# Another order of the work within a step of the second attention

### Which function is being tuned?

```python
def _L1_attn_ref(x, w_qkv, w_out):
    ...
    q, k, v = (qkv[:, :, 0], qkv[:, :, 1], qkv[:, :, 2])
    q = q / scale
    scores = jnp.einsum('bqhd,bkhd->bhqk', q, k)
    scores = jnp.where(causal_mask[None, None], scores, NEG)
    attn = jax.nn.softmax(scores, axis=-1)
    out = jnp.einsum('bhqk,bkhd->bqhd', attn, v).reshape(b, s, HIDDEN)
    return out @ w_out
...
x = x + _L1_attn_ref(_layernorm(x, axis=-1), L1_attn_w_qkv, L1_attn_w_out)
```

### Which lines change?

On each of three engines the instructions of one step stand in another order. TensorE: bank 0 and 1 are turned before the first scores, the second scores come after the projection, and the third scores after the weighting. ScalarE: the turned bank 1 is copied before the output bank, and exponential 1 comes after the copy of the next head's turned bank 0. VectorE: the first maximum precedes the reciprocal; the turned banks 1 and 2 are both subtracted before the second maximum, with the output's low part between them; the projected result is added between the second and the third maximum. The work itself and its sizes are the same.

```diff
--- before.py
+++ after.py
@@ -1663,23 +1663,31 @@
                 g = HALF * s + w
                 turning, scoring = not (last and v >= HALF), not (last and u >= HALF)
                 first = isinstance(s, int) and s == 0
-                for bank in range(3):
+                def turned(bank):
                     if turning:
                         if bank == 0:
                             pe.wait_ge(probs_ready, g + 2)
                         pe.wait_ge(turn_read, 3 * g + bank + 1)
                         turn(v, bank)
+
+                def scored(bank):
                     if scoring:
                         if bank == 0 and u == HALF:
                             pe.wait_ge(stacks_loaded, 16 * STACK_DMAS * (s + 1))
                         pe.wait_ge(exp_done, 3 * (g + LEAD - 1) + bank + 1)
                         scores(s, u, bank)
+
+                turned(0)
+                turned(1)
+                scored(0)
+                turned(2)
                 if w == 0 and not first:
                     pe.wait_ge(out_read, 2 * s)
                     project(s - 1, 0)
                 if w == 1 and not first:
                     pe.wait_ge(proj_read, 2 * s - 1)
                     project(s - 1, 1)
+                scored(1)
                 pe.wait_ge(turn_read, 3 * g + 3)
                 if w % GROUP == 0:
                     pe.wait_ge(values_placed, 2 * s + 1 + w // GROUP)
@@ -1689,6 +1697,7 @@
                 for k in range(BT):
                     done = weigh(w, k)
                 done.then_inc(weighed, 1)
+                scored(2)
 
             pe.wait_ge(stacks.first_loaded, 16 * STACK_DMAS)
             for u in range(LEAD):
@@ -1737,19 +1746,20 @@
                 v, u = w + 1, w + LEAD
                 turning, scoring = not (last and v >= HALF), not (last and u >= HALF)
                 first = isinstance(s, int) and s == 0
+                if turning:
+                    turned(s, v, 1)
                 if w == GROUP:
                     output_high(2 * s + 1)
                 if w == 0 and not first:
                     output_high(2 * s)
                 if turning:
-                    turned(s, v, 1)
                     turned(s, v, 2)
                 if scoring:
                     exps(s, u, 0)
-                    exps(s, u, 1)
                 if not (last and v + 1 >= HALF):
                     turned(s, v + 1, 0)
                 if scoring:
+                    exps(s, u, 1)
                     exps(s, u, 2)
 
             def output_high(n):
@@ -1821,25 +1831,26 @@
                 v, u = w + 1, w + LEAD
                 turning, scoring = not (last and v >= HALF), not (last and u >= HALF)
                 first = isinstance(s, int) and s == 0
+                if scoring:
+                    peak_of(s, u, 0)
                 if not (last and u > HALF):
                     invert(s, u - 1)
-                if scoring:
-                    peak_of(s, u, 0)
+                if turning:
+                    turned(s, v, 1)
                 if w == GROUP:
                     output_low(2 * s + 1)
                 if w == 0 and not first:
                     output_low(2 * s)
                 if turning:
-                    turned(s, v, 1)
+                    turned(s, v, 2)
                 if scoring:
                     peak_of(s, u, 1)
+                if w in (0, 1) and not first:
+                    add_projected(s - 1, w)
+                if scoring:
                     peak_of(s, u, 2)
-                if turning:
-                    turned(s, v, 2)
                 if not (last and v + 1 >= HALF):
                     turned(s, v + 1, 0)
-                if w in (0, 1) and not first:
-                    add_projected(s - 1, w)
                 if w == 2 and not first:
                     dve.wait_ge(weighed, HALF * s)
                     place(s, 1, 2 * s + 1)
```

### Where does the old version spend its time?

The page is one execution under the profiler, slowest core; times in us unless marked ns, Lnnn a source line. Parts: engine busy times, 40 slices in busy tenths (PEclk is TensorE's granted clock), DMA queues, the critical chain, the costliest instruction groups (busy, mean ns, idle before and its releaser), DMA issues. The chain is left out here.

```text
span 1575.6 us, 28728 instructions
## 1 busy us (share of the span) xinstructions
PE 1256.7 (80%) x8627; PEld 1105.0 (70%) x8659; DVE 1046.1 (66%) x2721; ACT 882.7 (56%) x2306; POOL 561.5 (36%) x814
## 2 busy tenths in 40 slices
PE   3799999999999999999519845678888886217993
PEld 2799989899999989898318744556667675116882
DVE  6576767677676767677474445478887886285444
ACT  5455656566565556555425525577887775325541
POOL 4122322323222313222036740265554441145772
PEclk8899999999999999999659985889999998558996
DMA  4000000000000000000502351765444401802335
GB/s 131 1 21 1 21 2 20 0 20 0 15 5 0 20 0 20 0 1 1 160 21 87 101 167 44 214 83 67 56 53 53 53 0 41 234 13 67 100 102 198
DMA packets 73275, 86.39 MB, mean 55 GB/s; under 512 B 6992, under 2 KB 65792, under 8 KB 73216
## 3 DMA queue, kind: packets, MB, share of 16 engines
q1 hardware_dynamic: 64000, 60.49, 16.7%
q0 software_dynamic: 9216, 25.18, 5.3%
HBM read 61.52 MB, written 24.12 MB: 54 GB/s over the span
## 5 line engine op out<-in xcount | busy, mean ns | idle before, releaser
L454 POOL TENSOR_TENSOR l0a_probs<-l0a_probs,a_inverse 128x128 f32<-128x128 f32 x64 | 25.7, 402 | 512.1 <-DVE a_inverse L761 512.1
L663 ACT ACTIVATE l0a_probs<-a_score,a_shift 128x128 f32<-128x128 f32 (+3 forms) x256 | 134.2, 526 | 69.9 <-DVE a_shift L756 63.9
L1723 ACT ACTIVATE a_probs<-a_score,a_shift 128x128 f32<-128x128 f32 (+3 forms) x256 | 134.7, 535 | 26.3 <-DVE a_shift L1795 25.2
L1812 DVE TENSOR_TENSOR a_pT_lo<-a_turn,a_pT_hi 128x384 fp32r<-128x384 f32 (+1 forms) x192 | 113.7, 594 | 47.6 <-ACT a_pT_hi L1734 47.6
L751 DVE CUSTOM_DVE_ANT_0 a_score<-a_score,l0c_causal_row 128x128 f32<-128x128 f32 (+3 forms) x256 | 123.3, 502 | 4.3 <-PE a_score L51 1.8
L769 DVE TENSOR_TENSOR a_pT_lo<-a_turn,a_pT_hi 128x384 fp32r<-128x384 f32 (+1 forms) x192 | 114.9, 599 | 13.4 <-ACT a_pT_hi L673 11.8
L673 ACT CAST a_pT_hi<-a_turn 128x384 fp32r<-128x384 f32 (+1 forms) x192 | 97.3, 511 | 42.2 <-PE a_turn L544 41.3
L1734 ACT CAST a_pT_hi<-a_turn 128x384 fp32r<-128x384 f32 (+1 forms) x192 | 93.4, 530 | 38.8 <-PE a_turn L1639 38.8
L1795 DVE TENSOR_REDUCE a_shift<-a_score 128x1 f32<-128x128 f32 (+3 forms) x256 | 111.6, 477 | 4.3 <-PE a_score L1631 4.3
L1605 POOL TENSOR_SCALAR a_probs<-a_probs,a_inverse 128x256 f32<-128x256 f32 (+2 forms) x192 | 110.2, 592 | 0.0
L456 POOL TENSOR_SCALAR l0a_probs<-l0a_probs,a_inverse 128x256 f32<-128x256 f32 (+2 forms) x192 | 109.9, 590 | 0.0
(11 more groups left out here) (369 smaller groups left out, 4577.3 us busy)
## 6 DMA issues: line engine op xcount, KB each, us to landing
l_qs<-qk_parts SPq DMA_DIRECT2D x56, 128.0 KB, 4.6
l_ks<-qk_parts SPq DMA_DIRECT2D x56, 128.0 KB, 8.1
qk_parts<-p_parts SPq DMA_DIRECT2D x16, 384.0 KB, 3.0
l1f_up_lo<-in_L_ffn_w_dram SPq DMA_DIRECT2D x4, 1408.0 KB, 11.8
token_rows<-ln_xn SPq DMA_DIRECT2D x8, 512.0 KB, 2.9
l0me_picked<-choice_outs SPq DMA_DIRECT2D x8, 512.0 KB, 7.4
l1f_up_lo<-choice_outs SPq DMA_DIRECT2D x8, 512.0 KB, 8.1
all_x<-in_L_attn_x_dram SPq DMA_DIRECT2D x4, 512.0 KB, 5.9
```

The source lines that it names most:

```text
L663: last = act.activation(probs[u % 2][:, TRI[i]:TRI[i] + (i + 1) * P], score_bank[bank][:, col:col + (i + 1) * P], ACT.Exp, bias=shift[:, u ...
L1723: last = act.activation(probs[u % 4][:, TRI[i]:TRI[i] + (i + 1) * P], score_bank[bank][:, col:col + (i + 1) * P], ACT.Exp, bias=shift[:, u ...
L1812: dve.tensor_tensor(pT[v % 2][1][:, at:at + width], turn_bank[group][:, 0:width], f32(pT[v % 2][0][:, at:at + width]), ALU.subtract).then_ ...
```

### How long did it take before?

| what | value |
|---|---|
| median of 3 runs | 1576.54 us (1575.51 to 1577.63) |
| the profiled execution, its own time | 1577.35 us |
| span of the profile | 1575.6 us |
| granted TensorE clock, mean of the span | 0.909 |
| second attention, first to last scores | 1021.1 to 1303.5 us |
| stretch 1180 to 1210 us: PE, DVE, ACT, POOL busy | 24.82, 24.64, 22.58, 14.65 of 30 us |
| granted clock in that stretch | 1.00 |

### What was expected?

No engine is full in the second attention; hand-overs between VectorE and ScalarE bound it. About 2.2 us gained less about 2.0 lost in a half gives 1.6 us over eight halves: 1575 us forecast, range 1565 to 1587.

### Did it help?

The kernel now needs 0.66% more time.

| | before | changed |
|---|---|---|
| median | 1576.54 us (5 runs, 1573.98 to 1578.80) | 1587.76 us (5 runs, 1584.14 to 1589.15) |
| ratio | | 1.0066, 95% interval 1.0047 to 1.0085 |
| span of the profile | 1575.6 us | 1582.4 us |
| the profiled execution, its own time | 1577.35 us | 1584.14 us |
| granted TensorE clock, mean of the span | 0.909 | 0.901 |

What follows compares the result with a forecast made beforehand.

Steps and rivals of the forecast that it cites:

- The sum of the forecast: Second attention: 0.2 us less in each of eight halves, 1.6 us in all, a tie within what could be sized.
- The work taken out of the old loop: Second attention: reciprocal and exponential 1 leave the loop, plus 0.5 us in projection or placing steps; about 2.2 us a half.
- Plain steps: Second attention, steps of 3.62 us: VectorE's own work, an estimated 3.45 us, becomes the limit, giving 0.17 us each.
- The two late steps: Steps where TensorE needs the output's low part: 0.7 to 1.0 us more, twice in a half, about 2.0 us.
- The other side: Plain steps keep their period, later output copies cost 1 us a half or more: 1585 us; slower by over 0.2%: 0.34.

### Why the forecast of a small gain was wrong

The second attention goes through eight halves of eight steps each, six of them in a loop. A step is measured here from one copy of the first turned bank on ScalarE to the next. Two steps in a half are late ones, in which TensorE waits until the output bank has been emptied: the step that leads to step 4, and the turn from one half to the next. The others are short ones; two of them are plain, and four also hold the adding of a projection or the placing of values.

**Main cause: TensorE's granted clock.** The change makes TensorE wait 2.0 us (step 4) and 2.6 us (turn of a half) for the low part of the output, where it waited 1.1 us. After 8 of these 12 waits in the loop's six halves the granted clock fell from 1.00 to 0.50, that is from 2.4 to 1.2 GHz, for about 3 us, in which TensorE ran the weighting (at the turn the projection too) that all other engines waited for. With useless matmuls put into these waits, the clock stayed at 1.00 and the kernel took 1569.4 us instead of 1587.8. The old order gained 0.29% when its waits were filled in the same way, with four matmuls each instead of eight; so 1.0066 for the change turns into about 0.999 (0.9959 by 0.9971) where both keep the clock, a tie within the noise. The sum of the forecast held the clock fixed: it had no term for a drop, and that is the step that failed. The term measures about 12 us in the six halves (37.6 us a half as the change stands, 35.6 with the waits filled), against some 3 us that the new order gains there otherwise (36.1 to 35.6 us a half, where 0.2 us was forecast). That is 9 of the 10 us by which the kernel became slower.

The Trainium skill, page "TensorE: Matmul & The Clock Gate", section "What's actually happening", says that the throttled clock is the default and that activity releases it. The trace agrees: 1.00 while TensorE is busy, 0.50 right behind a wait of 2 us, and 1.00 again some 3 us later. The same page, section "A second HAM failure mode: psum-queue depth-cycling", tells of a kernel whose short idle times between groups of matmuls make the clock swing between its two levels; this case shows it with waits of 1.1 to 3.0 us.

The forecast also took seven of the eight halves to run at full clock before the change. It was six: the first half began at 0.50, and in the last one the clock dropped behind a wait of 1.55 us. That drop was a sign of what a longer wait could do.

**The work taken out of the old loop: the sum right, partly by luck.** The forecast was 2.2 us in a half. The steps that gained give 0.77, 0.45, 0.52, 0.05, 0.52 and 0.06 us, together 2.4. The adding of a projection and the placing of values, 0.5 us each, did leave the loop: the four steps that hold them gave 2.3 us for the 2.0 expected. The two plain steps gave 0.1 for 0.3, so two misses cancel in the sum.

**Plain steps: too much.** It was said that they would fall from 3.62 to 3.45 us, VectorE's own work. They fell to 3.57. Another loop closes there, as far as the rows show: ScalarE's copy of the turned bank, exponential 1, then TensorE's second scores, the weighting, the third scores and the next turns. TensorE waits for exponential 1 in it:

```profile
1211.45 0.28 PE L1630 MATMUL a_score<-l_ks,l_qs 128*128 x1 [0.24 <-ACT a_probs L1732]
1211.57 0.22 PE L1631 MATMUL a_score<-all_causal_bf,all_ident_bf 128*128 128x128 bf16 x1
1211.60 0.48 PE L1647 MATMUL a_out<-a_pT_hi,a_both_parts 128*128 128x512 f32 x1
...
1212.91 0.39 PE L1630 MATMUL a_score<-l_ks,l_qs 128*128 x1
```

**The two late steps: right in size at full clock, wrong in what was left out.** They were to lose 0.7 to 1.0 us each. At full clock, with the waits filled, they lose 7.43 less 6.39, 1.04 us, and 5.68 less 4.88, 0.80 us. With the drop of the clock they lose 2.1 to 2.4 us at step 4, and 2.4 to 2.6 in the two halves where the clock dropped at the turn as well.

**The other side: only the time was near.** The way that the forecast named for a slower kernel gave 1585 us, by plain steps that keep their period and late copies of the output at 1 us a half. The measured time is near that by luck, for it came about in another way: the short steps together gained what they should, and the clock took back more.

What a single part does could not be read off alone. With the third scores put back ahead of the weighting the kernel took 1602.6 us, and with exponential 1 put back ahead of the copy of the turned bank 1611.5 us, both slower than the whole change: the new orders of the three engines fit one another, and part of one in the old order closes a longer loop. Only the output copies could be put back ahead of turned bank 1 with a gain (1581.2 us for the kernel, and 5.35 us for the step that leads to step 4 where the clock held). The late output copies in the otherwise old order weren't tried.

What decides whether a wait drops the clock is open too. With the output copies put back, the same 1.60 us did so at four step 4s of six and not at two; in the changed kernel the longer wait of 2.6 us ahead of the projection did so in only two of six halves; and with the third scores put back, a wait of 1.14 us did so in three of six, though waits of 1.07 to 1.14 us in the loop of the kernel before never did. That the waits matter is shown by filling them; how long one has to be isn't.

### What carries over to other kernels?

When an order of work lengthens one of TensorE's waits, price the wait twice: once as time, and once as a possible drop to half clock for the work behind it, most of all where that work is what everybody waits for. A few matmuls of no use in the wait, into a bank that is free, are a cheap test of this (here some 17 us, by the ratios to the kernel before: 1.0066 and 0.9959). And follow every loop through all engines before undoing or moving one part: taking a link out of the loop that limits exposes the next one, here 0.05 us below it instead of 0.17.

### What did the runs show of the hardware beyond the forecast?

A wait of only 1.55 us dropped the clock in the kernel before (last half, the matmul behind it 0.75 instead of 0.50 us), waits of 1.60 us did so at some places of the kernel with the output copies first, and waits of 1.14 us in three of six halves of the kernel with the third scores put back; waits of 1.1 us in the loop of the kernel before never did. A drop behind step 4 cost 1.3 to 1.6 us (6.96 to 7.32 for 5.68 us), a drop at the turn of a half 1.4 to 1.6 us (8.82 and 8.98 for 7.43 us).
